# Patch mixer of a four-layer image kernel: both halves in one written-out program, values begun under the norm

## The diff under test

The four blocks of a half, and the two halves, become one program without barriers between them, written out without loops. The eight PSUM banks are given to all stages by name. The value tiles go through a ring of three banks and begin right behind the last correlate step, while the other engines centre and square; the first eight value tiles are written out to SBUF (with their bias) and multiplied in later, and tiles 8 to 11 are used first. The squares are added on VectorE, so that the variance of a head takes one matmul; GpSimd makes the low part of value weight groups 2 to 5. The first output tile's weights and inputs are split while the last value tiles are made. The second half's patches are loaded, scaled and split, and its first query and key weights split, between output tiles 8 and 26 of the first half. For the first half this is done at the end of to_patches. The residual (rest_of_x) is loaded behind output tile 29. The core of the diff:

```diff
+def heads_of(slab, g):
+
+    return slab.rearrange("p r (e h) -> p r h e", h=4)[:, :, 2 * g:2 * g + 2, :]
+
+
+def to_patches(nc, io, image, mean, rstd, raw, x, w, scratch, const, tag):
...
+            for k, name in enumerate(("Wq", "Wk")):
+                sp.dma_start(raw[:, k], slabs(io[name])[0]).then_inc(next_in[k], 16)
             for half in range(2):
                 sp.wait_ge(moved, 8 * half + 8)
                 sp.dma_start(scratch["patches"][half], xt[:, :, N * half:N * half + N]).then_inc(stored, 16)
...
+            for k in range(2):
+                act.wait_ge(next_in[k], 16)
+                split_high(nc.scalar, w[k][:, 0], heads_of(raw[:, k], 0)).then_inc(w_high, 1)
             act.wait_ge(step, 6)
             nc.scalar.activation(std[:], var[:], ACT.Sqrt, bias=eps[:, 0:1]).then_inc(std_ready, 1)
...
+        @block.gpsimd
+        def _(pool):
+            for k in range(2):
+                pool.wait_ge(w_high, k + 1)
+                split_low(nc.gpsimd, w[k][:, 1], heads_of(raw[:, k], 0), w[k][:, 0]).then_inc(w_low, 1)
...
+            for b in range(2):
+                at = slice(256 * b, 256 * b + 256)
+                nc.vector.tensor_scalar(xs[:, :, at], xt[:, :, at], mean[:, b:b + 1], rstd[:, b:b + 1],
+                                        ALU.subtract, ALU.mult).then_inc(scaled, 1)
+            for b in range(2):
+                at = slice(256 * b, 256 * b + 256)
+                dve.wait_ge(x_high, b + 1)
+                split_low(nc.vector, x[:, 1, :, at], xs[:, :, at], x[:, 0, :, at]).then_inc(x_low, 1)
+
...
+def patch_mixer(nc, io, x, w, mean, rstd, raw, scratch, const, tag):
...
+    STEPS, SPLITS, SLABS, SPILLED, RING = 16, 24, 12, 8, 3
+    BANK_OF_ROW, LAST_ROWS = (3, 4, 5, 6, 7, 2, 0, 1), (6, 7, 5, 0, 1, 2, 3, 4)
+    USE_ORDER = [8, 9, 10, 11] + [v for n in range(8) for v in (n, 12 + n)] + list(range(20, 32))
+    USED_AT = {v: n for n, v in enumerate(USE_ORDER)}
...
+        bank = [ps(f"bank{k}", [128, N]) for k in range(8)]
+
+        square = qf
+        raw_out = [qf[:, k].rearrange("p d n -> p (d n)") for k in range(2)]
+        inverse = pf[:].rearrange("p k d n -> p (k d) n")
+        w_out = [src[k][:].rearrange("p k m n -> p (k m n)").rearrange("p (m r s c) -> p m r s c", m=2, r=8, c=C) for k in range(2)]
+        rest_of_x = store[:, 0]
+        xs = raw[:, 1]
+        to_freq_raw = [qf[:, 0, n, 0:256] for n in range(2)]
+        acc_q, acc_k, freq, bank_back = bank[0:2], bank[2], (bank[3:5], bank[5:7]), bank[7]
+        moments = bank[3:7]
+
...
+            def average(half, head):
+
+                pe.wait_ge(added_up, 28 * half + 25 + head)
+                pe.wait_ge(qf_out if head < 2 else pf_ready, 2 * STEPS * (half + 1))
+                pe.matmul(moments[head][:], over_dims[:], sums[:, head], start=True, stop=True).then_inc(mean_done, 1)
+
+            def variance(half, head):
+
+                pe.wait_ge(squares_added, 16 * half + 4 * head + 4)
+                pe.matmul(moments[head][:], over_dims[:], sums[:, head], start=True, stop=True).then_inc(var_done, 1)
+
+            def value(half, v):
+
+                if v < 2:
+                    pe.wait_ge(out[Q], 2 * STEPS * (half + 1) - 1 + v)
+                elif v == 2:
+                    pe.wait_ge(out[K], 2 * STEPS * (half + 1))
+                elif v < SPILLED + RING:
+                    pe.wait_ge(spilled, SPILLED * half + v - 2)
+                else:
+                    pe.wait_ge(used, 32 * half + USED_AT[v - RING] + 1)
+                d, g, k = v // 4, v // 2 % 2, v % 2
+                if k == 0:
+                    pe.wait_ge(low[g], SPLITS * half + STEPS + d)
+                for r in range(8):
+                    mm = split_product(pe, bank[v % RING][:], [w[g][:, m, r, k] for m in range(2)], [x[:, m, r] for m in range(2)],
+                                       r == 0, r == 7)
+                mm.then_inc(v_done, 1)
+
+            def output(half, j):
+                k = j % 2
+                pe.wait_ge(out_low, 32 * half + j + 1)
+                for r in (range(8) if j < 31 else LAST_ROWS):
+                    if j == 0:
+                        if r == 0:
+                            pe.wait_ge(std_ready, 4 * half + 4)
+                        elif r == 4:
+                            pe.wait_ge(o_out, 2 * STEPS * (half + 1))
+                        elif r >= 5:
+                            pe.wait_ge(used, 32 * half + 25 + r)
+                    mm = split_product(pe, bank[BANK_OF_ROW[r]][:], [w_out[k][:, m, r].rearrange("p s c -> p (s c)") for m in range(2)],
+                                       [u_out[:, k, m] for m in range(2)], j == 0, j == 31)
+                    if j == 31:
+                        mm.then_inc(acc_done, 1)
+                if j < 31:
+                    mm.then_inc(tile_done, 1)
+
+            for half in range(2):
+                T = STEPS * half + STEPS - 1
...
+                for t in range(STEPS):
+                    step(STEPS * half + t)
+                average(half, 0)
+                average(half, 1)
+                value(half, 0)
+                transform(T, K, 1)
+                back(T, 0)
+                value(half, 1)
+                back(T, 1)
+                value(half, 2)
+                average(half, 2)
+                average(half, 3)
+                value(half, 3)
+                variance(half, 0)
+                value(half, 4)
+                variance(half, 1)
+                value(half, 5)
+                value(half, 6)
+                value(half, 7)
+                variance(half, 2)
+                value(half, 8)
+                value(half, 9)
+                variance(half, 3)
+                for v in range(10, 32):
+                    value(half, v)
+                for j in range(32):
+                    output(half, j)
...
+            def take_square(half, head, i):
+
+                n = 16 * half + 4 * head + i
+                act.wait_ge(centred, n + 1)
+                if head == 0 and i < 2:
+                    act.wait_ge(pf_ready, 2 * STEPS * (half + 1))
+                else:
+                    act.wait_ge(squares_added, n - 1)
+                nc.scalar.activation(square[:, n % 2], store[:, head, 2 * i:2 * i + 2], ACT.Square).then_inc(squared, 1)
...
+            def spill_out(half, v):
+                d, head = v // 4, v % 4
+                act.wait_ge(v_done, 32 * half + v + 1)
+                act.wait_ge(kf_done if v >= 4 else qf_done, 2 * STEPS * (half + 1))
+                nc.scalar.activation(spill[:, v], bank[v % RING][:], ACT.Identity, bias=bias[2][:, d, head:head + 1]).then_inc(spilled, 1)
+
+            def shift(half, n):
+                v = USE_ORDER[n]
+                at = store[:, v % 4, v // 4]
+                act.wait_ge(normed_ready, 32 * half + n + 1)
+                nc.scalar.activation(at, at, ACT.Identity, scale=scale_shift[:, v // 4, 0:1], bias=scale_shift[:, v // 4, 1:2]
+                                     ).then_inc(affine_ready, 1)
...
+                spill_out(half, 0)
+                take_square(half, 0, 0)
+                take_square(half, 0, 1)
+                spill_out(half, 1)
+                split_value(half, 2)
+                take_square(half, 0, 2)
+                take_square(half, 0, 3)
+                spill_out(half, 2)
+                take_square(half, 1, 0)
+                take_square(half, 1, 1)
+                spill_out(half, 3)
+                take_square(half, 1, 2)
+                take_square(half, 1, 3)
+                split_value(half, 3)
+                root(half, 0)
+                take_square(half, 2, 0)
+                take_square(half, 2, 1)
+                spill_out(half, 4)
+                root(half, 1)
+                take_square(half, 2, 2)
+                take_square(half, 2, 3)
+                spill_out(half, 5)
+                split_value(half, 4)
+                take_square(half, 3, 0)
+                take_square(half, 3, 1)
+                spill_out(half, 6)
+                take_square(half, 3, 2)
+                take_square(half, 3, 3)
+                spill_out(half, 7)
+                split_value(half, 5)
+                root(half, 2)
+                shift(half, 0)
+                shift(half, 1)
+                root(half, 3)
+                for n in range(2, 32):
+                    v = USE_ORDER[n]
+                    if n == 2:
+                        split_value(half, 6)
+                    shift(half, n)
+                    if v % 2 and 11 <= v < 2 * STEPS - 3:
+                        split_value(half, (v + 3) // 2)
+                    if n == 28 or n == 29:
+                        split_out(half, n - 28)
+                for j in range(2, 32):
+                    split_out(half, j)
+                    if half == 0 and j == 10:
+                        act.wait_ge(v_done, 32)
+                        for b in range(2):
```

(148 more changed lines are left out.)

627 lines of the change are left out of this document (243 added, 384 removed).

## The computation

```python
def _L1_conv_ref(x, Wq, bq, Wk, bk, Wv, bv, ln_scale, ln_bias, Wout, bout):   # P = 8, DIM = 16, HEADS = 4
    q = _proj_heads(x, Wq, bq)          # 8x8 patches: 1024 patches, 1024 inputs -> 4096 features
    k = _proj_heads(x, Wk, bk)
    v = _proj_heads(x, Wv, bv)
    qf = jnp.fft.rfft2(_to_patch(q))    # over the 8x8 pixels of a patch
    kf = jnp.fft.rfft2(_to_patch(k))
    out = jnp.fft.irfft2(qf * kf, s=(P, P))
    out = _from_patch(out)
    mu = out.mean(-1, keepdims=True)
    var = ((out - mu) ** 2).mean(-1, keepdims=True)
    out = (out - mu) * jax.lax.rsqrt(var + LN_EPS) * ln_scale + ln_bias
    out = v * out
    ...
    y = _conv_patch(out, Wout, bout)    # 4096 features -> 1024
    ...
x = x + _L0_conv_ref(_gn(x), ...)
x = x + _L1_conv_ref(_gn(x), ...)
x = x + _L2_conv_ref(_gn(x), ...)
x = x + _L3_conv_ref(_gn(x), ...)
```

## Baseline

| | us |
|---|---|
| median of 3 runs | 3770.6 (3767.28 to 3778.46) |
| profiled execution, its own time | 3778.49 |
| its span in the profile | 3776.6 |
| PE busy | 3326.9 (88%) |
| PE weight load busy | 2752.9 (73%) |
| DVE busy | 1507.1 (40%) |
| ACT busy | 1788.8 (47%) |
| POOL busy | 1538.5 (41%) |
| mean granted TensorE clock | 0.951 of full speed |

### Its profile

How to read it: one execution, slowest core, us unless ns; L and a number is a source line. 1 busy time by engine, 2 the same in 40 slices (tenths; PEclk the granted TensorE clock), 3 DMA queues, 4 the chain that set the end, 5 groups by cost and what they waited for, 6 DMA issues and landing times. The chain is left out here.

```text
span 3776.6 us, 92981 instructions
## 1 busy us (share of the span) xinstructions
PE 3326.9 (88%) x39928; PEld 2752.9 (73%) x39928; DVE 1507.1 (40%) x1831; ACT 1788.8 (47%) x1879; POOL 1538.5 (41%) x1130
## 2 busy tenths in 40 slices
PE   4999998569998699999898979999798987599997
PEld 3888888369998567775587757777487863399997
DVE  5778775301111334434543444434544444311111
ACT  2566655345653254553443444554444431365550
POOL 6787774066663034333250014334143000276660
PEclk9999999889999799999999989999899998799998
DMA  0233334687774621221114431221122343767775
GB/s 16 69 114 123 108 114 142 186 201 181 179 182 121 187 89 48 86 89 45 65 69 111 117 109 51 83 89 45 46 92 66 109 122 50 186 184 185 182 183 145
DMA packets 267438, 431.51 MB, mean 114 GB/s; under 512 B 34343, under 2 KB 113065, under 8 KB 265641
## 3 DMA queue, kind: packets, MB, share of 16 engines
q1 hardware_dynamic: 255322, 405.51, 38.4%
q10 hardware_dynamic: 11792, 21.12, 1.5%
HBM read 309.11 MB, written 114.29 MB: 112 GB/s over the span
## 5 line engine op out<-in xcount | busy, mean ns | idle before, releaser
L759 PE MATMUL c_acc<-c_shifted,c_filt 128*32 128x192 f32 (+8 forms) x16384 | 574.3, 295 | 72.5 <-DVE c_filt L823 49.1
L759 PEld LDWEIGHTS c_acc<-c_shifted,c_filt 128*32 128x32 f32 x16384 | 559.5, 166 | 84.4 <-issue 79.9
L790 POOL TENSOR_TENSOR c_filt<-c_filt 64x2048 f32<-64x2048 f32 x64 | 362.6, 5666 | 596.7 <-DMA c_filt<-filters_dram 596.7
L1411 POOL TENSOR_TENSOR v_normed<-store,rstds 128x512 f32<-128x512 f32 x64 | 164.2, 2586 | 272.8 <-ACT v_affine L1430 180.0
L1260 POOL TENSOR_TENSOR sums<-sums,store 128x512 f32<-128x512 f32 x64 | 176.8, 2763 | 230.7 <-DVE store L1203 230.7
L844 ACT ACTIVATE c_filt<-c_filt 64x1024 f32<-64x1024 f32 (+2 forms) x128 | 250.0, 1953 | 43.9 <-DMA c_filt<-filters_dram 35.8
L805 DVE TENSOR_TENSOR c_both<-c_acc,c_odd 128x256 f32<-128x256 f32 x64 | 31.3, 489 | 574.0 <-ACT c_odd L850 574.0
L845 ACT ACTIVATE c_filt<-c_filt 64x1024 f32<-64x1024 f32 (+2 forms) x128 | 258.0, 2016 | 0.0
L138 PE MATMUL q_acc_q<-xn,q_w_q 128*128 128x512 f32 x512 | 205.2, 401 | 39.4 <-DVE xn L133 39.4
L129 ACT ACTIVATE o_w<-o_raw 128x1024 fp32r<-128x1024 f32 x64 | 131.1, 2048 | 219.8 <-PE o_acc L140 188.4
L138 PE MATMUL o_acc<-o_u,o_w 128*128 128x512 f32 x512 | 204.8, 400 | 23.1 <-DVE o_u L133 23.1
(11 more groups left out here) (192 smaller groups left out, 8472.7 us busy)
## 6 DMA issues: line engine op xcount, KB each, us to landing
c_shifted<-spectrum_dram SPq DMA_DIRECT2D x256, 270.0 KB, 4.1
filters_dram<-f_stage SPq DMA_DIRECT2D x128, 512.0 KB, 3.9
c_filt<-filters_dram SPq DMA_DIRECT2D x256, 256.0 KB, 5.0
raw_weights<-in_L_conv_Wk SPq DMA_DIRECT2D x16, 2048.0 KB, 7.6
raw_weights<-in_L_conv_Wv SPq DMA_DIRECT2D x16, 2048.0 KB, 7.5
o_raw<-in_L_conv_Wout SPq DMA_DIRECT2D x128, 256.0 KB, 3.7
raw_weights<-in_L_conv_Wq SPq DMA_DIRECT2D x15, 2048.0 KB, 7.6
spectrum_dram<-s_rows SPq DMA_DIRECT2D x128, 136.0 KB, 2.4
```

What stands on the lines that cost most here:

```text
L759: mm = nc.tensor.matmul(acc[k % 2][phase][32 * s:32 * s + 32, 0:B, LAGS * kb:HALF], filt[:, k, phase, :, :, 4 * kb + s].rearrange("p j c - ...
L790: nc.gpsimd.tensor_tensor(filt[0:64, k, SUM], filt[0:64, k, EVEN], filt[0:64, k, ODD], ALU.add).then_inc(filt_summed, 1)
```

## Expected

TensorE was taken to bound the kernel where the change acts. Norm 84, values to output 26, half to half 10 and start 10 sum to 130 us saved, giving 3641 us, from 3612 to 3688.

## Measured

New time over old: 0.9716, so faster.

The changed kernel takes 3668.47 us, against 3774.12 us for the kernel before in the same comparison: 105.7 us less, a ratio of 0.9716 (95% interval 0.9699 to 0.9732). The profiled execution took 3663.93 us, its span is 3662.1 us; the span before was 3776.6 us.

A forecast was written before the change was run, and what follows sets the result against it.

The forecast's parts named there:

- the norm: Stretch from 1770 to 1830 us: eleven value tiles fill TensorE's time, gaining about 42 us per half, 84 in all.
- values to output: Join of value and output stages: 30 matmuls, 7 us of work, in 20 us; 13 us removed twice, 26 us.
- half to half: Join of the halves: 26 us lost in 50 us; preparing between output tiles gives 15 us back, net 10 us.
- the start: The 30 us before 1310, with ten matmuls: 10 us go.
- What bounds the kernel: Value stage: TensorE bounds it, 443 matmuls in 100 us at full clock; the change gains nothing there.
- eight summing matmuls: Norm: matmuls summing variances, left over after the value tiles fill the time, about 5 us.
- 12 us for stalls: Norm, per half: order not fitting everywhere and GpSimd's slower splits delaying tiles 6 to 11, 12 us.
- GpSimd's value splits as slow: Norm: GpSimd's slower splits delay value tiles 6 to 11, counted within 12 us of stalls.
- the preparation between output tiles: First half's output stage: preparing the second half costs some 15 us, as an output tile's high-then-low chain takes nearly 5.4 us.
- the reload and the barrier: Start: with the constants, they no longer precede scaling and splitting, so 10 us go.
- The way to the other side: Norm and output stage: value tiles stopped 50 us per half, output held up 50 us more; about 3785 us; slower 0.03.

The follow-up runs named there:

- the four experiments: Each from the changed kernel: values behind the norm again, 3730.96 us; start waits moved, 3657.65; GpSimd's value splits cut to an eighth, 3646.77; those splits given to VectorE, 3658.35.

## Looking back

### Why the prediction was right on the whole, and where its terms were wrong

The forecast was 3641 us, from 3612 to 3688; measured were 3668.5 us, 105.7 us less than before where 130 were forecast. The main cause of the measured gain is that TensorE now makes value tiles while the other engines centre, square and invert. With the value tiles put back behind the norm, and all else of the change kept, the kernel took 3731.0 us, 65.4 us more than the changed kernel by the median of the executions compared (3665.6 us), and in its second half, which no long stall disturbed, 243.4 in place of 207.3 us from the last key tile to the first output tile. The rest is the joins, as the traces show it: values to output lost 11.9 and 11.5 us in the two halves before and nothing now, and half to half 19.3 us before and nothing now.

That the sum came so near is in part luck. By the stretches of the two traces the norm gave 63 us where 84 were forecast, values to output 23 (26), half to half 24 (10) and the start -1 (10): what the norm and the start fell short of, half to half made up in part.

- **What bounds the kernel** (TensorE; no gain inside the value stage): right. Before and after, 443 matmuls start in 100 us at a granted clock of 1.00 in the middle of the values.

- **Norm, forecast 42 us a half, measured 32: the step that was mis-sized.** The forecast filled 60 us of the norm with value tiles and took off 5 us for eight summing matmuls and 12 us for stalls. In the first half the first value tile began 64.2 us behind the last key tile before and 5.8 us now, but from the last key tile to the end of the twelfth value tile it is 99.3 us, where twelve tiles at 5.43 us are 65.2. The 34 us between are 14.2 us of waits, 6.6 us of summing matmuls, 5.6 us of the last step's transforms, and 7.6 us by which the matmuls of the tiles started later than one in 0.226 us. So the stalls were sized nearly right. For the summing matmuls the forecast took eight records of 0.635 us; the trace has two for each of the eight, 16 in all. The transforms stand there before as well, mostly outside the forecast's 60 us. The last 7.6 us were put at nothing: 5.0 of them fall in two stretches, from 1801.2 to 1808.0 and from 1849.0 to 1855.8 us, in which the granted clock was half and a matmul took 0.427 us; each began while TensorE waited (2.8 and 5.8 us). The other 2.6 us are longer first intervals where TensorE changes between kinds of matmul.

- **What stood behind most of the waits** was not in the forecast either. It had GpSimd's value splits as slow, not as a stop to VectorE: an addition of two SBUF tensors, 0.67 us alone, took 5.77 us beside such a split, and the 28 additions of a half took 31.1 us. With GpSimd's four value splits of a half cut to an eighth, the additions took 21.8 us, TensorE's waits up to the twelfth value tile fell to 5.6 us, and the stretch from the last key tile to the first output tile fell from 208.0 to 195.1 us, so these splits cost 12.9 us of the half. With the four splits given to VectorE the kernel took 3658.4 us, within the noise of the changed one: handing them to GpSimd had gained nothing. Operations of VectorE that read only one tensor of SBUF were not held: centring, whose second input lies in PSUM, kept its 1.2 us beside a split, and the reciprocal its 3.35 us. The Trainium skill, in "SBUF — State Buffer", section "Who interferes with whom", says that VectorE and GpSimd share one pair of SBUF ports under an exclusive lock, that a VectorE instruction with two SBUF inputs contends with a GpSimd one that reads SBUF, and that one with at most one SBUF input outside the 2-port modes does not. The trace agrees, by the times just given.

- **What was left at the end of the norm** was order: the last wait, 5.8 us, was for the first use of a value tile, which VectorE made only at 1850.3 us, behind its two last reciprocals and a split. The operand of that use was ready at 1835.0 us, and VectorE stood idle for 4.4 us between those two reciprocals. Another order was not tried.

- **Values to output, forecast 26 us, measured 23.4**: right. The first output tile was split while the last value tiles ran, and the 20 us around the join hold 90 matmuls in place of 30.

- **Half to half, forecast 10 us, measured about 24: too small.** The gap of 19.3 us went, the second half's correlate stage became 8.6 us shorter (its first step took 26.2 us in place of 33.0, at full clock at once and with its constants there), and the preparation between output tiles cost the output stage only 4.0 us against the kernel before, 5.7 us against the second half of the same kernel. The forecast had put 15 us on it, on the ground that an output tile's splitting already takes nearly the tile's time; but the tiles behind the preparing operations were only 0.4 to 1.5 us longer than the usual 5.6 us. This is the best of five traces with the same preparation: in the profiled executions of the four experiments this stage took 186.7 to 188.7 us, 7 to 9 us more than before, and its longest tile 8.9 to 9.7 us. What differs is mainly a transfer: the weights of output tile 17 are loaded behind the 2 MB key slab of the second half, and ScalarE waited 6.5 to 7.3 us for them in those four, 4.6 us here. That the other preparing operations fell into time in which ScalarE and VectorE waited anyway is read from the tile times. Neither was tested.

- **Start, forecast 10 us, measured a loss of about 1: the step that failed.** From the first group statistic to the first query tile it is 31.6 us in place of 33.6, and the correlate stage behind it is 3.0 us longer. The forecast counted the reload and the barrier that went and did not look at what came: two GpSimd splits beside VectorE's statistics, so that two operations of 64 elements took 3.98 and 5.43 us in place of 0.24 and 0.22, and a wait of ScalarE for the norm's scale and shift ahead of the first eviction, which it does not need. With that wait moved to its first use, and the splits begun later, the kernel took 3657.7 us, and the correlate stage of the first half 448.4 in place of 459.5 us. The later splits gave nothing, as they then held the scaling of the patches, 11.21 in place of 2.60 us.

- The way to the other side that the forecast priced at 3785 us does not come to that by its own terms: 50 us in each half and 50 us in the output stage on top of 3641 us are 3791 us, and with the 12 us of stalls taken out first 3767 us. Neither came near: the norm's waits were 14.2 us.

- The unchanged stages of the two traces differ by 3.3 us, which no part of the change explains.

### What to carry to other kernels

When work is put under another stage, price it per engine and per join, and read from the trace what it will run beside: a GpSimd operation beside VectorE operations with two SBUF inputs did not run in parallel here, so work moved there from VectorE can gain nothing while the busy shares look better. Count what the bounding engine still has to do in the stretch that is to be filled. When block starts are merged, let each engine wait for a constant where it uses it, and not at the top. When a large load is put between small ones, ask which small one comes behind it, and who waits for that.

### What the runs showed of the hardware

Where both read two tensors of SBUF, VectorE and GpSimd excluded each other for whole instructions, also where the one that waited was small: 64 elements a partition took 5.43 us. It went both ways: beside a VectorE split of 4.52 us, a GpSimd multiplication of 128x512, else 1.3 us, took 4.78 us. An operation of VectorE with one tensor input was held as well where it was the scaling of 128x2048 float32 in SBUF (11.21 in place of 2.60 us for two).

What I had not expected is how long it can last. Where GpSimd had a queue of multiplications with no gap, one VectorE split waited not only for the running one but for 17 more, to the end of that queue, and lasted 24.81 us; with the values put back behind the norm one of 22.27 us stands in the trace. In other places of the same kernels VectorE got its turn behind one multiplication, or two, and such a split lasted 3.9 to 5.0 us. The Trainium skill, in "SBUF — State Buffer", section "Who interferes with whom", says that whoever issues first has the shared ports for the whole instruction, and that the other fully blocks. Here the measurement goes further, as the waiting engine can lose its turn again and again. What decides which of the two gets it stays open: the two long splits began 1.0 and 1.1 us behind the start of the running multiplication, and others that began so got the next turn.

The granted clock was lower where TensorE waited more: in the 100 us behind the last key tile it was 0.93 with the value tiles made under the norm (14.2 us of waits), 0.88 in the kernel before (22.8 us) and 0.74 with the values behind the norm (40.6 us).
